# A seven-product pair for tiles 2 and 3, weight maxima spread by TensorE, and negative means tile by tile

## What was changed

Tiles 2 and 3 are scored as a pair, numbered -1, with the seven products, in a stretch of the streams rewritten for it. Its combination of g is made by GpSimd between the second and the third set of key sums; products of that pair wait for single steps of the sums, and the third and fourth set of sums use other scratch space than the first two. The last quarter of adj's tile 3 is loaded later, since its place serves as scratch. The maxima of the weights go to all partitions by a transpose of TensorE and a reduction of VectorE, not by a reduction of GpSimd. ScalarE copies `wk_t` instead of VectorE. Three fewer of the filling matmuls are run at the start, and for row groups 3 to 7 the negative means are computed in four operations instead of one.

```diff
@@ constants
-    FIRST = 4
+    FIRST = 2
+    LOOPED = 4
+    SUM_STEPS = 15
@@ SyncE
-            for g in range(GROUPS):
+            for g in range(GROUPS - 1):
...
                 for q in range(PAIRS):
+                    if t == 1 and q == 2:
+                        sp.wait_ge(t_built, 3)
+                        load_adj(0, 3, 3)
                     transpose_pair(0, t, q)
@@ GpSimd
-            nc.gpsimd.memset(pool_warm[:, 0:1], 0.0).then_inc(pool_ready, 1)
             nc.gpsimd.memset(spare, 1.0).then_inc(spare_ready, 1)
-            pool.wait_ge(pool_ready, 1)
-            nc.gpsimd.partition_all_reduce(pool_warm[:, 1:2], pool_warm[:, 0:1], P, ABSMAX)
-
-            for n in range(2):
-                pool.wait_ge(w_max_ready, n + 1)
-                nc.gpsimd.partition_all_reduce(w_gmax[:, n:n + 1], w_max[:, n:n + 1], P, ABSMAX
-                                               ).then_inc(w_gmax_ready, 1)
...
+            def combine(n):
+
+                step = 5 * (n + 1)
+                pool.wait_ge(gf_ready, n + 2)
+                nc.gpsimd.tensor_tensor(gf[:, S1], gf[:, S3], gf[:, A22], ALU.add).then_inc(combined, 1)
+                pool.wait_ge(combined, step + 1)
+                nc.gpsimd.tensor_tensor(gf[:, S2], gf[:, S1], gf[:, A11], ALU.subtract).then_inc(combined, 1)
+                nc.gpsimd.tensor_tensor(gf[:, S3], gf[:, A11], gf[:, S3], ALU.subtract).then_inc(combined, 1)
+                pool.wait_ge(combined, step + 2)
+                nc.gpsimd.tensor_tensor(gf[:, S4], gf[:, A12], gf[:, S2], ALU.subtract).then_inc(combined, 1)
+                pool.wait_ge(combined, step + 4)
+                nc.gpsimd.tensor_copy(ga[:, n % 2, 0], gf[:]).then_inc(combined, 1)
+                pool.wait_ge(combined, step + 5)
+                nc.gpsimd.tensor_tensor(ga[:, n % 2, 1], gf[:], ga[:, n % 2, 0], ALU.subtract).then_inc(ga_ready, 1)
...
             for c in range(PAIRS):
 
-                step = 15 * c
+                if c < 2:
+                    r1, r2 = p5[:, 0, :], p5[:, 1, :]
+                elif c == 2:
+                    r1, r2 = prob[:, 3, 3 * PAIR:3 * PAIR + BANK], prob[:, 3, 3 * PAIR + BANK:4 * PAIR]
+                else:
+                    r1, r2 = sum_r1[:, :], sum_r2[:, :]
+
+                step = SUM_STEPS * c
                 pool.wait_ge(ht_lo_done, 2 * c + 2)
+                if c == 2:
+                    combine(-1)
+                    pool.wait_ge(ht_full, GROUPS)
                 if c == PAIRS - 1:
                     pool.wait_ge(v_lo_done, GROUPS)
+                    pool.wait_ge(score_full, PAIRS * FIRST)
                 if c > 0:
                     pool.wait_ge(t_built, c)
...
-            for n in range((TILES - FIRST) // 2):
...
+            for n in range((TILES - LOOPED) // 2):
+                combine(n)
@@ TensorE
+            def spread_max(n):
+
+                pe.wait_ge(w_max_ready, n + 1)
+                nc.tensor.transpose(w_max_rows[n], w_max[:, n:n + 1].to_broadcast([P, P]), ident[:]
+                                    ).then_inc(w_spread, 1)
...
-                if first:
-                    pe.wait_ge(t_built, b + 1)
-                if not (first and b == 0):
+                if head:
+                    pe.wait_ge(t_step, SUM_STEPS * b + 9)
...
             transpose_h(0)
+            spread_max(0)
             weight_product()
-            keep_busy(ps_s[:, 0, BANK:PAIR], 12)
+            keep_busy(ps_o[:, 0, :], 11)
             transpose_h(1)
-            keep_busy(ps_s[:, 0, BANK:PAIR], 3)
+            spread_max(1)
+            keep_busy(ps_o[:, 0, :], 1)
...
-            g_tile(0, 2, ps_g[:, 0, :])
+            g_pair(0, -1)
...
             weigh_values(0, 0, 0)
-            score_chunk(2, 0)
-            score_chunk(2, 1)
-            g_tile(0, 3, ps_g[:, 1, :])
+            products_1_5(0, -1, 0)
+            g_pair(0, 0)
+            products_2_6(0, -1, 0)
             weigh_values(0, 0, 1)
-            score_chunk(2, 2)
-            weigh_values(0, 0, 2)
...
+            for b in range(PAIRS - 1):
+                s = 2 + 3 * b
+                products_1_5(0, -1, b + 1)
+                weigh_values(0, s // CH, s % CH)
+                products_3_7(0, -1, b)
+                products_2_6(0, -1, b + 1)
+                weigh_values(0, (s + 1) // CH, (s + 1) % CH)
+                product_4(0, -1, b)
+                weigh_values(0, (s + 2) // CH, (s + 2) % CH)
+
             products_1_5(0, 0, 0)
-            weigh_values(0, 1, 2)
-            score_chunk(3, 6)
             weigh_values(0, 1, 3)
+            products_3_7(0, -1, 3)
             products_2_6(0, 0, 0)
             weigh_values(0, 1, 4)
-            score_chunk(3, 7)
+            product_4(0, -1, 3)
             weigh_values(0, 1, 5)
@@ ScalarE
+            nc.scalar.copy(wk_t[:].rearrange("p a b -> p (a b)"), ps_o[:, 1, :]).then_inc(wk_t_ready, 1)
...
+            seed_b(0, -1, 0)
+            keep_p5(0, -1, 0)
             high_parts(0, 0, 3)
-
+            copy_g_pair(0, 0)
+            seed_d(0, -1, 0)
             bias_of(0, 1)
             exp_pair(0, 1, 0)
             high_parts(0, 1, 0)
-            g_high(0, 3, ps_g[:, 1, :])
-            exp_pair(0, 1, 1)
-            high_parts(0, 1, 1)
-            copy_g_pair(0, 0)
-            exp_pair(0, 1, 2)
-            high_parts(0, 1, 2)
-            exp_pair(0, 1, 3)
-            high_parts(0, 1, 3)
+            for b in range(1, PAIRS):
+                seed_b(0, -1, b)
+                keep_p5(0, -1, b)
+                exp_pair(0, 1, b)
+                high_parts(0, 1, b)
+                seed_d(0, -1, b)
@@ VectorE
+                if g < 3:
+                    nc.vector.scalar_tensor_tensor(out=neg_mean[:, tiles], in0=mean_var[:, tiles, 0:1], scalar=-1.0,
+                                                   in1=rstd[:, tiles], op0=ALU.mult,
+                                                   op1=ALU.mult).then_inc(rstd_ready, 1)
+                else:
+                    for t in range(g * BPC, (g + 1) * BPC):
+                        last = nc.vector.tensor_scalar(neg_mean[:, t, :], mean_var[:, t, 0:1], rstd[:, t, :], -1.0,
+                                                       ALU.mult, ALU.mult)
+                    last.then_inc(rstd_ready, 1)
...
-                dve.wait_ge(w_gmax_ready, n + 1)
+                dve.wait_ge(w_spread, n + 1)
+                nc.vector.tensor_reduce(w_gmax[:, at], w_max_rows[n], AX_X, ALU.max).then_inc(w_chain, 1)
...
+            finish_c11(0, -1, 0)
+            for b in range(PAIRS):
+                add_c12(0, -1, b)
+                add_c22(0, -1, b)
+                scale_c12(0, -1, b)
+                if b < PAIRS - 1:
+                    finish_c11(0, -1, b + 1)
+                else:
+                    finish_c11(0, 0, 0)
+                scale_c22(0, -1, b)
+                if b < PAIRS - 1:
+                    low_parts(0, 1, b)
+                    finish_c21(0, -1, b)
+                else:
+                    finish_c21(0, -1, b)
+                    low_parts(0, 2, 0)
+                    low_parts(0, 2, 1)
+                if b == 2:
+                    result(0, 0)
+                    low_parts(0, 1, 3)
```

More of the change, by code:

```diff
@@ L48, in gnn_layer @@
     LEAD = 6
-    FIRST = 4
+    FIRST = 2
+    LOOPED = 4
     PRODUCTS = 7
-    LOOPS = (TILES - FIRST - 4) // UNROLL
+    SUM_STEPS = 15
+    LOOPS = (TILES - LOOPED - 4) // UNROLL
     A11, S3, A12, A22, S1, S2, S4 = range(PRODUCTS)
@@ L65, in sem @@
             return ctx.enter_context(nc.semaphore(name))
-        pool_warm = sb("pool_warm", [P, 2])
         ln_eps = sb("ln_eps", [P, 1])
@@ L84, in gnn_layer @@
         v_hl = sb("v_hl", [P, TILES, 2 * D], F16)
+        with ExitStack() as unused:
+            sum_r2 = unused.enter_context(nc.sbuf_tensor("sum_r2", [P, BANK], F32))
         g_hi = sb("g_hi", [P, 2, DC, P], F16)
@@ L98, in gnn_layer @@
         gf = sb("gf", [P, PRODUCTS, P])
+        with ExitStack() as unused:
+            sum_r1 = unused.enter_context(nc.sbuf_tensor("sum_r1", [P, BANK], F32))
         ga = sb("ga", [P, 2, 2, PRODUCTS, P], F16)
@@ L148, in gnn_layer @@
         ident_step = sem("ident_step")
-        pool_ready = sem("pool_ready")
         spare_ready = sem("spare_ready")
@@ L157, in gnn_layer @@
         w_max_ready = sem("w_max_ready")
-        w_gmax_ready = sem("w_gmax_ready")
+        w_spread = sem("w_spread")
         w_chain = sem("w_chain")
@@ L219, in h_bank @@
             return ps_s[:, 1, :].rearrange("p (d n) -> p d n", d=DC) if g == 1 else ps_g[:, :, :]
+        w_max_rows = (ps_s[:, 0, BANK:BANK + P], ps_s[:, 0, BANK + P:BANK + 2 * P])
         m_product_out = ps_s[:, 0, 0:DC * D].rearrange("p (c n) -> p c n", c=DC)
@@ L236, in block_count, with is_head @@
         def block_count(i, n, b):
-            return lin(i, 2 * PAIRS, PAIRS * n + b)
+            return lin(i, 2 * PAIRS, PAIRS * (n + 1) + b)
+        def is_head(i, n):
```

(92 more changed lines are left out.)

2 lines of the change are left out of this document (removed).

## The program it belongs to

```python
# x: 4096 x 256, adj: 4096 x 4096, W_Q, W_K, W_V: 256 x 256, all float32
h = jnp.maximum(_layernorm(x, axis=-1), 0.0)
scores = jnp.einsum('nd,md->nm', h @ W_Q, h @ W_K)
scores = scores * adj * (1.0 / sqrt(256))
attn = jax.nn.softmax(scores, axis=1)
return x + attn @ (h @ W_V)
```

## Where the time went without the edit

| | |
|---|---|
| runs, us | 702.83, 705.83, 703.76 |
| profiled execution, its own time | 705.75 us |
| its span | 703.9 us |
| TensorE busy | 693.8 us (99%) |
| VectorE busy | 501.2 us (71%) |
| ScalarE busy | 428.3 us (61%) |
| GpSimd busy | 149.9 us (21%) |
| TensorE busy from 0 to 20 us | 17.27 us |
| from 20 to 60 us | 38.37 us |
| from 60 to 100 us | 40.00 us |
| from 100 to 110 us | 8.47 us |
| from 110 to 300 us | 190.00 us |
| granted clock of TensorE | 1.00 in all of these stretches |

### One profiled run, no edit

The page is one execution under the profiler, slowest core; times in us unless marked ns, Lnnn a source line. Parts: engine busy times, 40 slices in busy tenths (PEclk is TensorE's granted clock), DMA queues, the critical chain, the costliest instruction groups (busy, mean ns, idle before and its releaser), DMA issues. The chain is left out here.

```text
span 703.9 us, 12202 instructions
## 1 busy us (share of the span) xinstructions
PE 693.8 (99%) x3975; PEld 387.5 (55%) x3975; DVE 501.2 (71%) x1011; ACT 428.3 (61%) x661; POOL 149.9 (21%) x159
## 2 busy tenths in 40 slices
PE   8999999999999999999999999999999999999998
PEld 4675545555555555555555555555555555554556
DVE  7968554677776767777677677776776777767792
ACT  6766416655575666656566665656566666566780
POOL 1499990301103020300202020110302020020010
PEclk9999999999999999999999999999999999999999
DMA  9933994999999999999999999999999999999596
GB/s 313 352 113 77 198 212 98 223 216 225 215 227 222 198 210 243 214 214 219 212 229 219 219 224 236 213 211 223 223 226 217 218 218 222 223 223 205 110 184 161
DMA packets 298969, 147.94 MB, mean 210 GB/s; under 512 B 269504, under 2 KB 282560, under 8 KB 298944
## 3 DMA queue, kind: packets, MB, share of 16 engines
q1 hardware_dynamic: 298944, 147.62, 98.6%
HBM read 76.28 MB, written 4.19 MB: 114 GB/s over the span
## 5 line engine op out<-in xcount | busy, mean ns | idle before, releaser
L595 PE MATMUL ps_o<-v_hl,parts_t 128*128 128x512 f16 x960 | 324.7, 379 | 1.2 <-DMA parts_t<-parts 1.1
L597 PE MATMUL ps_o<-v_hl,parts_t 128*128 128x256 f16 x960 | 261.7, 273 | 0.0
L1181 DVE TENSOR_TENSOR parts<-prob,parts 128x1024 f16<-128x1024 f32 x119 | 155.7, 1309 | 121.3 <-ACT parts L908 121.1
L898 ACT ACTIVATE prob<-prob,exp_bias,exp_scale 128x1024 f32<-128x1024 f32 x128 | 158.7, 1240 | 1.1
L908 ACT CAST parts<-prob 128x1024 f16<-128x1024 f32 x120 | 125.6, 1046 | 52.4 <-DMA parts_t<-parts 51.0
L595 PEld LDWEIGHTS ps_o<-v_hl,parts_t 128*128 128x128 f16 x960 | 93.9, 98 | 115.1 <-DMA parts_t<-parts 4.7
L1132 DVE CUSTOM_DVE_ANT_0 prob<-ps_s,prob,p_max 128x512 f32<-128x512 f32 x154 | 115.0, 747 | 22.9 <-issue 15.4
L942 ACT COPY ps_s<-ps_s 128x512 f32<-128x512 f32 x56 | 31.9, 570 | 145.0 <-DVE p_max L1132 140.2
L597 PEld LDWEIGHTS ps_o<-v_hl,parts_t 128*128 128x128 f16 x960 | 93.9, 98 | 33.2
L416 POOL TENSOR_TENSOR gf<-gf 128x128 f32<-128x128 f32 x14 | 12.3, 875 | 447.2 <-ACT gf L916 447.2
L536 PE MATMUL ps_s<-ht_hi,ga 128*128 128x512 f16 x168 | 63.7, 379 | 1.8 <-POOL ga L425 1.5
(11 more groups left out here) (147 smaller groups left out, 884.2 us busy)
## 6 DMA issues: line engine op xcount, KB each, us to landing
prob<-in_adj_dram SPq DMA_DIRECT2D x128, 512.0 KB, 4.9
x_out<-in_x_dram SPq DMA_DIRECT2D x32, 128.0 KB, 4.5
out_dram<-x_out SPq DMA_DIRECT2D x32, 128.0 KB, 4.4
prob<-in_x_dram SPq DMA_DIRECT2D x7, 512.0 KB, 8.7
parts_t<-parts SPq DMA_TRANSPOSE x120, 5.8
prob<-in_x_dram SPq DMA_DIRECT2D x2, 256.0 KB, 2.9
w_in<-in_L_gnn_W_Q_dram SPq DMA_DIRECT2D x1, 256.0 KB, 4.8
w_in<-in_L_gnn_W_K_dram SPq DMA_DIRECT2D x1, 256.0 KB, 5.0
```

Source lines behind the costliest of these rows:

```text
L595: nc.tensor.matmul(ps_o[:, j % 2, :], parts_t[:, q, 0, col, :], v_hl[:, m, :], start=(m == 0), stop=False)
L597: last = nc.tensor.matmul(ps_o[:, j % 2, 0:D], parts_t[:, q, 1, col, :], v_hl[:, m, 0:D], start=False, stop=(m == TILES - 1))
L898: nc.scalar.activation(v, v, ACT.Exp, bias=exp_bias[:, j % 2:j % 2 + 1], scale=exp_scale[:, 0:1], accum_out=p_sum[:, j % UNROLL, q:q + 1]) ...
L1181: nc.vector.tensor_tensor(parts[:, q % 2, 1, :], prob[:, j % ABUFS, q * PAIR:(q + 1) * PAIR], parts[:, q % 2, 0, :], ALU.subtract).then_in ...
```

## Forecast, written ahead of the run

TensorE was taken as the bound, with GpSimd deciding the gain: operands near 105 us plus 8.4 us of work start the loop at 113.4 to 113.8 instead of 115.3 us, 1.5 us won, giving 702.2 us, range 699.2 to 706.2.

## Measured

The edit cost 0.65% of the run time.

The changed kernel takes 708.81 us (median of 9 runs, 707.35 to 710.58) against 704.64 us for the kernel before, measured beside it (9 runs): ratio 1.0065, 95% interval 1.0048 to 1.0081. It is 0.65% slower. The profiled execution took 708.81 us, with a span of 707.0 us (before: 705.75 and 703.9).

The account below looks back on a forecast made before the run.

Parts of the forecast that it names:

- the old wait of 1.5 us: Kernel before: TensorE's only idle time from 57 us on, 1.53 us, for GpSimd's operands before tiles 4 and 5.
- the collisions: GpSimd's last two key sums beside VectorE's subtractions: 0.93 us each, six or seven expected; without them 699.7 us.
- 8.4 us of work: TensorE's work from the operands of tiles 4 and 5 to the loop, 8.4 us instead of 10.3.
- the new start costs nothing: Kernel start: held by VectorE's own queue, so the forecast counted nothing there.
- The way to slower: GpSimd still starts sums at 26.69 us, operands come at 110, kernel 707.5 us; slower by over 0.5% had chance 0.12.

Follow-up runs that it names:

- the new start alone: Kernel before with only the start's changes (weight maxima by TensorE and VectorE, wk_t copied by ScalarE, fewer filling matmuls, negative means tile by tile): 705.89 us, ratio 1.0014.
- the old start: Changed kernel with the start of before put back, GpSimd's partition reductions included, and tiles 2 and 3 still the pair: 713.88 us, ratio 1.013.

## Review

### Why the prediction was wrong

The forecast was 702.2 us, 1.5 us faster than before, in a range up to 706.2. Measured were 708.81 us against 704.64, slower by 0.65%. There are two causes, each shown by taking it away. The main one is TensorE's wait of 3.25 us for GpSimd's operands of tiles 4 and 5 with the half clock behind it: with one combination left out of GpSimd's queue (the one that the scores of tiles 2 and 3 need), so that nothing waits, the kernel took 703.41 us (ratio to before 0.9991 instead of 1.0065). The other is that the change moved every large tensor by 32 bytes in SBUF, to places where the transposing DMAs of the last stretch are slower: with 32 unused bytes put back the changed kernel took 705.74 us (ratio 1.003), and with them taken away the kernel before took 705.8 (ratio 1.0026).

Step by step:

- That TensorE would lose 12 of 96 matmuls, 2.6 us, and could win 4.1 us with the old wait of 1.5 us: near. With the wait gone the loop started 3.7 us earlier than before (111.66 against 115.36 us). But the 1.5 us belong to the one profiled execution: in that of the same instructions with all tensors 32 bytes lower, GpSimd began 1.8 us earlier and TensorE did not wait for it, and the loop started at 114.80.
- That GpSimd would decide it, begin its sums near 20 us once the partition reductions are gone, begin the combination near 56 and end the sums near 100 us: right (20.32, 55.98 and 100.3 us). With the reductions kept it began at 25.36 and the kernel took 713.88 us.
- That the operands would come near 105 us: 1.5 us short. The last combination took 6.2 us and not 4.8, since work of VectorE ran beside it; the forecast had charged the collisions to the sums alone. The Trainium skill, "SBUF — State Buffer", section "Who interferes with whom", says that a VectorE instruction with two SBUF inputs contends with a GpSimd instruction that reads SBUF. The trace agrees: GpSimd's 128-column subtraction takes 0.46 us alone and 1.43 us when it starts 0.35 us behind VectorE's subtraction for the low parts.
- That TensorE would want these operands at about 102 us and wait some 3 us: the wait of 3.25 us came out by luck. TensorE was there at 103.3 us, and both ends of the wait were more than 1 us late.
- That a wait of some 3 us costs 3 us, and 8.4 us of work follow: this is the step that failed ahead of the loop. Behind 3.25 us of idle time the granted clock was 0.52 (the lower level, 1.2 GHz) from 107 to 110 us, and the 8.4 us took 10.1. With the idle time filled by 14 matmuls nobody reads, the clock stayed at 1.00 and the same work took 8.45 us. That kernel took 707.04 us, which agrees, though the gain in its time is within the noise. Before, 1.53 us of idle time had left the clock alone, and the forecast took that for granted at twice the length.
- That the new start costs nothing: this is the step that failed at the end of the kernel. Its instructions do cost nothing, nor do they gain the kernel before anything (705.89 us with the new start alone, 705.8 with only the tensors moved), but dropping an 8-byte tensor moved the others by 32 bytes. The transposes of the last tile then land in 4.7 us instead of 4.0, TensorE waits 1.4 us for them, and the stretch from the first weighing of tile 30 to the end takes 25.8 us instead of 23.9. There is no row of the kernel before that shows this; what could be known is that `pool_warm`, which the change drops, was declared ahead of all other tensors. The Trainium skill, "DMA: Bandwidth & Descriptors", section "How a descriptor splits into AXI transactions", says that a transfer that does not start at a multiple of 256 bytes fetches from the boundary below and pays for the bytes it does not use. `ht_hi`, `parts` and `t_hi` start at multiples of 256 before and 32 bytes below one after, and the direction agrees; that this is the mechanism, whether 64 or 128 bytes would do as well, and which of the two addresses of a transpose matters, no run here shows. Nor is it shown why the transposes in the loop, among other transfers, land no later at the new addresses (5.5 to 5.6 us against 5.7 to 5.9).
- The way to slower that the forecast named, GpSimd beginning at 26.69 us, did not happen. Its price of 707.5 us was a little over its own sum (110 + 8.4 us at the loop instead of 115.4, 706.8 us) and too low all the same: the kernel with the old start took 713.88 us, with a low clock (0.50 from 109 to 112 us) behind 4.7 us of idle time and a longer loop.

The terms add up: from the forecast of 702.2 us, 1.5 us for the later operands, 1.7 for the clock and 1.9 for the last stretch give 707.3. The rest is largely the base: the forecast started from 703.76 us, the median of three runs, and nine give 704.64.

What stays open: with the wait gone the loop began 3.7 us earlier, but the kernel was only 0.1% faster than before. The last stretch takes back 1.9 us of it. The loop itself may take back more: at the new addresses it took 563.1 and 563.4 us in the profiles of the two kernels without the pair, and 564.4 to 565.6 us in those of the five with it. TensorE waited 1.0 to 3.8 us for turned probabilities in the loops of the kernels with the pair, and 0.4 to 1.1 us in those without; these waits lie at other places in each, and what sets them was not isolated. Nor were the new order and the old addresses tried together.

### What to carry to other kernels

Where a change hands more work to a helper engine, write down when its last product is wanted and put ready work of the main engine ahead of that wait, not behind it: moving three calls of TensorE, with no work left out, won back 3.3 of the 4.6 us that the ratio of 1.0065 stands for. Price idle time of TensorE at what it does to the clock: here 3.25 us cost 4.95, with the 1.7 us of the low clock. And when a change drops or adds a small tensor, look at the addresses of all that DMA transposes touch: 8 bytes were worth 0.3% of this kernel. And do not read a difference of a microsecond at one place from two single profiles as an effect of the change.

### What the hardware showed that was not expected

- In the last 25 us, where little else is transferred, DMA transposes from SBUF to SBUF ran at about 290 GB/s in a full slice with tensors at multiples of 256 bytes, and at about 217 GB/s with the same tensors 32 bytes lower, in two kernels each; one transpose of 128x2048 float16 landed in 4.0 and in 4.7 us. In the loop the landing did not differ that way.
- GpSimd stood idle for 7.5 to 10 us between its partition reduction and its next tensor operation (10.09 us before, 7.54 with the tensors 32 bytes lower, 9.05 with the old start put back), though the key sums' input was ready from about 20 us. Without the reduction it started within 0.3 us of its input.
- VectorE and GpSimd slow each other in both directions: beside GpSimd's sums one operation on 128 columns took VectorE 0.28 us and three of the same shape 1.01 to 1.35 us, and GpSimd's own went from 0.46 to 0.90 and 1.43 us beside VectorE.
